# Scores of a chunked recurrence: 128 small column-strip products replaced by 48 full-array products, with a mixed row of keys

### What is the reference?

```python
wc = jnp.cumsum(w, axis=-2)                       # within a chunk of 32
kw = k * jnp.exp(wc[..., -1:, :] - wc)            # keys decayed to the chunk's end
wkv = jnp.einsum('bhncd,bhncp->bhndp', kw, v)
decay = jnp.exp(wc[:, :, :, -1, :])
# S <- S * decay + wkv, from chunk to chunk
qe = q * jnp.exp(wc - w)
o_inter = jnp.einsum('bhndp,bhncd->bhncp', wkv_new, qe)
ke = k * jnp.exp(-wc)
A = jnp.einsum('bhnid,bhnjd->bhnij', qe, ke)
A = jnp.where(tril(ones(32, 32), -1), A, 0.0)
o = o_inter + jnp.einsum('bhnij,bhnjp->bhnip', A, v) + diag[..., None] * v
...
x = x + recurrence(xn) * silu(ffn(xn))            # x: (16, 2048, 1024), 4 heads, DK 128, DV 256
```

### What was edited?

Each block and head gets three products of 64 moving columns over the full array. The first takes `ke` of all four chunks against the queries of the even chunks, the second a row of keys `k` against the queries of the odd chunks, the third the 64 columns of `sb_x64` as before. For the second, the odd chunks of `sb_k` are overwritten by those of `sb_ke` at the end of `cross_factors` (a drain and one copy of 128 x 1024 elements on DVE), so that one row holds the keys for the even chunk (decayed to its end) and for the odd chunk (its diagonal). Entries that no score needs are also written and then masked, or overwritten by the third product. The blocks of scores are also moved: one ahead of each g product of the second half.

```diff
@@ cross_factors (DVE) @@
             for h in range(NH):
-                i = e.tensor_tensor(
+                e.tensor_tensor(
                     out=ks_rows[:, :, h, :].rearrange("p b (c j) -> p b c j", j=CH),
                     in0=sb_k[:, h, :].rearrange("p (b c j) -> p b c j", c=4, j=CH),
                     in1=sb_Gs[:, NST * h:NST * h + NST, :].unsqueeze(3).broadcast_to(
                         [128, NST, 4, CH]),
                     op=ALU.mult)
-            i.then_inc(v_fac, 1)
+            e.drain()
+            odd = [b[:].rearrange("p h (c f j) -> p (h c) f j", f=2, j=CH
+                                  )[:, :, 1, :] for b in (sb_k, sb_ke)]
+            e.tensor_copy(out=odd[0], in_=odd[1]).then_inc(v_fac, 1)
@@ scores (TensorE) @@
-            P_mt = PB[t]
             b = 128 * t
             for h in range(NH):
-                o0 = 128 * h
-                for c in range(4):
-                    q0 = b + 32 * c
-                    e.matmul(P_mt[32 * c:32 * c + 32, o0 + 32 * c:o0 + 32 * c + 32],
-                             sb_ke[:, h, q0:q0 + 32], sb_q[:, h, q0:q0 + 32],
-                             start=True, stop=True, tile_position=(0, 32 * c),
-                             skip_group_check=True)
-                for c in range(2):
-                    q0 = b + 32 * c
-                    e.matmul(P_mt[32 * c:32 * c + 32, o0 + 64:o0 + 128],
-                             sb_x64[:, h, q0:q0 + 32],
-                             sb_x64[:, h, b + 64:b + 128],
-                             start=True, stop=True, tile_position=(0, 32 * c),
-                             skip_group_check=True)
-                for c in (2, 0):
-                    q0 = b + 32 * c
-                    i = e.matmul(P_mt[32 * c:32 * c + 32,
-                                      o0 + 32 * c + 32:o0 + 32 * c + 64],
-                                 sb_k[:, h, q0:q0 + 32],
-                                 sb_q[:, h, q0 + 32:q0 + 64],
-                                 start=True, stop=True, tile_position=(0, 32 * c),
-                                 skip_group_check=True)
+                po = PB[t][:, 128 * h:128 * h + 128].rearrange(
+                    "p (i j s) -> p i j s", i=2, j=2)
+                qs = sb_q[:, h, b:b + 128].rearrange("p (i j s) -> p i j s",
+                                                     i=2, j=2)
+                e.matmul(po[:, :, 0], sb_ke[:, h, b:b + 128], qs[:, :, 0],
+                         start=True, stop=True, skip_group_check=True)
+                e.matmul(po[:, :, 1], sb_k[:, h, b:b + 128], qs[:, :, 1],
+                         start=True, stop=True, skip_group_check=True)
+                i = e.matmul(PB[t][0:64, 128 * h + 64:128 * h + 128],
+                             sb_x64[:, h, b:b + 64], sb_x64[:, h, b + 64:b + 128],
+                             start=True, stop=True, skip_group_check=True)
             i.then_inc(t_mt, 1)
@@ the g product (TensorE) @@
                 if half == 1:
-                    for t in range(NST if kt_by_dma(it) else 2):
-                        scores(it, t)
+                    scores(it, 0)
                     ks_transpose(it, 0)
                 for t in range(NST):
                     if half == 1:
                         e.wait_ge(a_g, 8 * it + t + 1)
-                    if half == 1 and t == 2 and not kt_by_dma(it):
-                        scores(it, 2)
-                        e.wait_ge(a_ksT, 4 * it + 1)
-                        scores(it, 3)
+                    if half == 1 and t:
+                        if t == 3 and not kt_by_dma(it):
+                            e.wait_ge(a_ksT, 4 * it + 1)
+                        scores(it, t)
                     for c in range(NC):
```

### Where does the old version spend its time?

One profiled execution on the slowest core, in us unless ns is written; L12 is line 12 of the kernel. 1 busy time (PEld: TensorE's weight loads), 2 busy tenths in 40 slices (PEclk: granted clock), 3 DMA queues, 4 the chain that ended last, 5 costly groups with the idle time before them and its releaser, 6 DMA issues.

```text
span 1598.0 us, 26578 instructions; the slowest of 8 cores (1594.5 to 1598.0 us)
## 1 busy us (share of the span) xinstructions
PE 1570.0 (98%) x9132; PEld 741.7 (46%) x9296; DVE 1100.2 (69%) x1936; ACT 464.5 (29%) x836; POOL 195.1 (12%) x387
## 2 busy tenths in 40 slices
PE   7999999999999999999999999999999999999998
PEld 5444544445444444444444444444444444444454
DVE  6666866667666687676875858748587485864866
ACT  3253221533225321253111531224312243122411
POOL 3120411113111031101200012000110002100000
PEclk9999999999999999999999999999999999999999
DMA  9999979997899589997667675662655435554223
GB/s 169 182 168 187 174 157 206 163 158 145 211 194 187 146 152 232 236 190 216 157 161 214 134 219 136 201 178 101 178 147 200 145 103 175 139 198 145 88 91 93
DMA packets 129474, 266.71 MB, mean 167 GB/s; under 512 B 71039, under 2 KB 75456, under 8 KB 123968
## 3 DMA queue, kind: packets, MB, share of 16 engines
q0 software_dynamic: 24704, 85.54, 34.0%
q1 hardware_dynamic: 86928, 93.15, 21.7%
q10 hardware_dynamic: 17712, 86.31, 16.1%
HBM read 290.98 MB, written 42.47 MB: 209 GB/s over the span
## 4 chain that ended last, share of the span: by engine, by line
PE 96%; DMA 2%; issue 1%; DVE 0%; POOL 0%; ACT 0%; SPq 0%; POOLq 0%; ACTq 0%; DVEq 0%
PE PB L1500 21%; PE PB L1507 20%; PE PB L1553 20%; PE PB L1836 7%; PE PB L1864 7%; PE PB L1693 7%; PE PB L1797 3%; PE PB L1781 3%; PE PB L1571 2%; PE PB L1735 1%; PE PB L1652 1%; PE PB L1639 1%; PE PB L1641 1%; DMA sb_wd<-kept_wd 1%; DMA sb_gu<-w_gu 1%
## 5 line engine op out<-in xcount | busy, mean ns | idle before, releaser
L1507 PE MATMUL PB<-sb_xnT,sb_gu 128*128 128x512 bf16 x1489 | 357.1, 379 | 1.6
L1500 PE MATMUL PB<-sb_xnT,sb_gu 128*128 128x512 bf16 x1467 | 350.9, 379 | 6.1 <-issue 4.6
L1553 PE MATMUL PB<-sb_wd,sb_hall 128*128 128x512 bf16 x1502 | 337.5, 379 | 2.5 <-DMA sb_wd<-kept_wd 0.7
L1149 DVE SCALAR_TENSOR_TENSOR sb_xin<-PB,sb_xb,sb_dT 128x512 bf16<-128x512 f32 x320 | 217.7, 743 | 101.3 <-PE PB L1571 101.2
L854 ACT ACTIVATE sb_scr<-PB 128x512 bf16<-128x512 f32 x192 | 113.8, 597 | 510.8 <-PE PB L1507 460.2
L1507 PEld LDWEIGHTS PB<-sb_xnT,sb_gu 128*128 128x128 bf16 x1520 | 148.8, 98 | 179.2
L1553 PEld LDWEIGHTS PB<-sb_wd,sb_hall 128*128 128x128 bf16 x1536 | 149.3, 98 | 172.8 <-issue 1.6
L1500 PEld LDWEIGHTS PB<-sb_xnT,sb_gu 128*128 128x128 bf16 x1520 | 141.1, 98 | 176.5 <-issue 19.4
L1048 DVE SCALAR_TENSOR_TENSOR sb_hall<-PB,sb_scr 128x512 bf16<-128x512 f32 x192 | 131.2, 687 | 130.4 <-ACT sb_scr L854 130.2
L863 ACT ACTIVATE sb_wc<-PB 128x512 bf16<-128x512 f32 x64 | 38.2, 597 | 307.6 <-PE PB L1553 307.6
L1864 PE MATMUL PB<-sb_ring,sb_xin 128*128 128x512 bf16 x494 | 110.9, 379 | 1.8 <-issue 1.3
(11 more groups left out here) (182 smaller groups left out, 1559.0 us busy)
## 6 DMA issues: line engine op xcount, KB each, us to landing
sb_gu<-w_gu POOLq DMA_DIRECT2D x85, 512.0 KB, 14.3
sb_ring<-kept_ring ACTq DMA_DIRECT2D x34, 1024.0 KB, 6.4
sb_gu<-kept_gu ACTq DMA_DIRECT2D x65, 512.0 KB, 3.8
sb_xin<-x SPq DMA_DIRECT2D x48, 512.0 KB, 6.2
sb_wd<-kept_wd ACTq DMA_DIRECT2D x21, 768.0 KB, 6.0
kept_gu<-sb_gu SPq DMA_DIRECT2D x24, 512.0 KB, 10.1
sb_ring<-w_g POOLq DMA_DIRECT2D x20, 512.0 KB, 17.1
sb_ring<-w_v POOLq DMA_DIRECT2D x16, 512.0 KB, 13.7
```

Source lines behind the costliest of these rows:

```text
L1149: e.scalar_tensor_tensor(out=sb_xin[:, p, c, :], in0=PM[j][:], scalar=sb_xb[:, n, c:c + 1], in1=sb_dT[:, c, :], op0=ALU.add, op1=ALU.mult) ...
L1500: e.matmul(GB[p][:], sb_gu[:, sl, 0, c, :], sb_xnT[:, c, :], start=(c == 0), stop=(c == NC - 1))
L1507: i = e.matmul(UB[p][:], sb_gu[:, sl, 1, c, :], sb_xnT[:, c, :], start=(c == 0), stop=(c == NC - 1))
L1553: i = e.matmul(PB[u % 2][:], sb_hall[:, hc, 128 * t:128 * t + 128], sb_wd[:, wd_slot_of(half, g), j, :], start=(k == 0 and j == 0), stop=( ...
```

### What were the times without the change?

| | |
|---|---|
| measured, median of 3 | 1603.88 us (1601.72 to 1607.77) |
| profiled execution, its own time | 1599.58 us |
| its span, slowest core | 1598.0 us (cores 1594.5 to 1598.0) |
| granted TensorE clock | 1.0 on all cores |
| TensorE matmul busy | 1570.0 us, 98% |
| TensorE weight load busy | 741.7 us, 46% |
| DVE busy | 1100.2 us, 69% |
| ScalarE busy | 464.5 us, 29% |
| GpSimd busy | 195.1 us, 12% |
| chain that ended last | TensorE 96%, DMA 2%, issue 1% |

### Did it help?

The edit cost 1.6% of the run time.

The changed kernel takes 1631.28 us (1630.86 to 1631.55) against 1604.74 us of the kernel before in the same rounds: ratio 1.0163, 95% interval 1.0152 to 1.0175. It is slower by 26.5 us. A second set of rounds, in which the kernel before was at 1600.18 us, gave 1630.36 us and a ratio of 1.0188 (1.0171 to 1.0206), 30.2 us. The profiled executions, 1598.0 and 1630.0 us on their slowest cores, lie 32.0 us apart.

A forecast was written before the change was run, and what follows sets the result against it. The prediction took TensorE, busy for 98% of the span, to bound the kernel. It summed 1603.9 - 1 (scores) + 4 (copy and drain on DVE) = 1607 us, range 1600 to 1613 us.

The forecast's parts named there:

- That TensorE bounds the kernel, and that only its stream or a new wait for DVE could move the time: Whole kernel: TensorE is busy 98% of the span, so only its own stream or new waits for DVE change the time.
- The price of the 48 new products: Scores on TensorE: 48 full-array products take 1.3 to 1.6 us per macro tile, changing the total by -1.8 to 0 us.
- a cost of changing shape: TensorE behind the old scores: 0.16 us seen there; the saving of 0.2 us per macro tile at best was mostly this change.
- Old scores at 1.53 us per macro tile: Removed part on TensorE: 128 small score products with the shape changes around them take 1.53 us per macro tile, 12.2 us in all.
- The copy's cost: DVE ahead of the mixing of g: copy and drain 0.7 us, slack 0.2 us, so 0.5 us per macro tile reaches TensorE, 4 us in all.
- That moving the scores between the g products hides nothing: Score blocks placed between g products on TensorE: no time is hidden, since the engine is full either way.
- The later selects on DVE: Selects of the scores on DVE, now later: they still end before the output products need them.
- The way to a faster kernel: Copy at twice the assumed rate, fitting the slack, and shape changes costing more than 0.16 us: about 1601 us.

### Why was the prediction wrong?

**The main cause.** The change costs 26.5 to 30.2 us because each head's third score product has only 64 weight columns, while the two ahead of it and those behind have 128. TensorE switches between two shapes of its array, and loses a moment at each switch: 0.12 to 0.13 us between starts going in and 0.15 us coming out, where products of one shape start 0.029 us apart. With two switches per head, 4 heads and 32 blocks of 128 rows, the scores take 39.7 us on each core, 27.6 us more than before the change; the copy on DVE adds 3.9 us. With that one product widened to 128 weight columns and everything else kept, the kernel took 1602.96 us, 3.1 us above the kernel before; the change as made took 1630.36 us. The Trainium skill states the rule on the page "TensorEngine Tiling (Array Packing)", section "Key Properties": a change of tiling mode, not merely of tile, drains TensorE; its section "Available Configurations" lists 128x64 as a configuration apart from 128x128. The trace agrees in that every change between the two shapes has its pause, and that changes of column strip within one shape have none. It also shows that a plain product without any tile position counts as a shape of its own as soon as its weights have 64 columns.

**That TensorE bounds the kernel, and that only its stream or a new wait for DVE could move the time: right.** Both happened, and their sum by the traces, 31.5 us, covers the 30.2 us measured.

**The price of the 48 new products: the step that failed.** The forecast took all of them as full-array products and gave them 1.3 to 1.6 us per macro tile, a saving of up to 1.8 us in all. 32 of the 48 are full-array products; the diff shows the other 16 with `sb_x64[:, h, b:b + 64]`, 64 columns, as the weights. The forecast knew of a cost of changing shape, for which it took 0.16 us of issue behind the old scores, and credited the new code with no change at all, where it has eight per block. A macro tile has 32 of them, which at 0.16 us would have been 5.1 us per macro tile on top; they came to 3.6 us (4.96 us for the scores as changed, less 1.4 us for 48 products of one shape). The 0.16 us itself was a gap in the records: the trace of that core lacks the first 512-column product behind the scores, and on core 1, which has it, it starts 0.11 us behind the last score. The rate itself was well judged: with all 12 products of a block in one shape they took 0.35 us, 1.4 us per macro tile. The Trainium skill's page "TensorE: Matmul & The Clock Gate", section "Back-to-back issue gap", gives about 25 ns as the floor for products of up to 64 columns; measured here are 29 ns.

**Old scores at 1.53 us per macro tile: right in size.** With both edges they cost about 1.5 us (4.96 us less the 3.50 us by which a macro tile became longer). It was 128 small products, a head's eight in 0.08 us, with one change of shape in and one out for all four blocks in six of the eight macro tiles; no pause stands between one column strip and the next. The forecast saving of 0 to 1.8 us would have come with one shape throughout: with the third product widened and the copy left out the kernel took 1598.35 us, 1.8 us less than the kernel before.

**The copy's cost: right in kind and in sum, partly by luck.** The forecast had 0.7 us for copy and drain, less a slack of 0.2 us, so 0.5 us reaching TensorE per macro tile, 4 us in all. The copy took 0.43 us and DVE fell behind by 0.50 us with the drain. TensorE lost 0.42 us in six macro tiles (0.15 us ahead of a mixing product and 0.27 us ahead of the gate product behind it) and 0.71 and 0.63 us in the other two, 3.9 us in all. The copy was cheaper than assumed and the slack almost nothing, and the two errors cancel. With the third product widened, leaving the copy out moved the kernel from 1602.96 us (ratio 1.0018) to 1598.35 us (0.9992).

**That moving the scores between the g products hides nothing: right against full-width products, but the placement did matter.** With the changed scores put back where the old ones stood, all blocks ahead of the g products, the kernel took 1640.0 us, 10 us more: where four such blocks ran in a row the granted clock fell, in most macro tiles, to about its lower level (0.53 over 3 us in one of them), and the g products behind began at that level. The later selects on DVE cost nothing that shows, as forecast: with the third product widened, the copy left out and the new placement kept, the ratio was 0.9992.

**The way to a faster kernel.** The forecast named one: a copy that fits the slack of DVE, and changes of shape that cost more than 0.16 us. The changes of shape were the point, but the new code added them.

### What carries over to other kernels?

Before pricing a small product by its columns, write down the shape of array of every product in its order (weight rows x weight columns) and count the places where it changes; each costs here about 0.1 us more than a neighbour of equal shape, three to four small products' worth. Before taking an "issue" gap for a pause, compare the count of records with the count of products in the program, or look at another core. If a product of another shape cannot be avoided, put all of them side by side: ordering the same 12 products as eight and four took the kernel from 1630 to 1609 us. Widening weights to 128 columns cost TensorE no time at 64 moving columns (0.029 us against 0.03 us), and can be used where the extra rows may be written. On a full TensorE even a copy of 0.43 us on another engine is paid, when that engine is without a pause there.

### What did the runs show of the hardware that was not expected?

- Stretches rich in changes of shape count as busy in the profile (TensorE was 99% busy before and after, while the kernel became slower). With 5 us of them in a row the granted clock fell in five of six macro tiles on the slowest core, 3 to 5 us after their start, to 0.5; 1.24 us of them between g products left it at 1.00. No run separates the changes of shape from the small size of the products as the reason.
- At a change of shape the weight load starts with its product (both at 1353.31 us), where within one shape it starts one product earlier (1333.31 us for the product at 1333.34 us).
- Products with 64 weight columns were no slower than those with 128 when side by side: 0.03 and 0.029 us apart.
- Three products that overwrite parts of one another's rows in one bank of PSUM follow each other at 0.029 us, without a wait for the overlap.
